# Placing three batches' rows in the expert table on GpSimd instead of VectorE, with the rank matmuls six chunks later

**Trace summary.** The page is one execution under the profiler, slowest core; times in us unless marked ns, Lnnn a source line. Parts: engine busy times, 40 slices in busy tenths (PEclk is TensorE's granted clock), DMA queues, the critical chain, the costliest instruction groups (busy, mean ns, idle before and its releaser), DMA issues.

```text
span 345.2 us, 6147 instructions
## 1 busy us (share of the span) xinstructions
PE 310.9 (90%) x1961; PEld 141.2 (41%) x1962; DVE 221.3 (64%) x620; ACT 157.4 (46%) x351; POOL 137.0 (40%) x169
## 2 busy tenths in 40 slices
PE   6887999998999989899989999999998759999992
PEld 2432332343244433244342344342256425666661
DVE  7836685887477779986877876757557902433331
ACT  1400035674376545456644466565553004555550
POOL 2037002333554633736513022423217732555653
PEclk9996657999899979999985599899999998999998
DMA  6168015744317805135421131003002342343310
GB/s 231 35 212 184 7 43 179 210 124 138 110 48 239 233 25 154 40 103 180 119 76 59 35 97 50 26 22 96 0 3 77 107 129 63 105 130 106 98 35 0
DMA packets 31766, 33.94 MB, mean 98 GB/s; under 512 B 4040, under 2 KB 25422, under 8 KB 31724
## 3 DMA queue, kind: packets, MB, share of 16 engines
q1 hardware_dynamic: 29976, 30.39, 30.1%
q0 software_dynamic: 1760, 3.16, 2.7%
HBM read 19.62 MB, written 14.51 MB: 99 GB/s over the span
## 4 chain that ended last, share of the span: by engine, by line
PE 67%; DVE 17%; DMA 5%; issue 4%; SPq 2%; POOL 2%; ACT 2%; POOLq 0%; DVEq 0%; ACTq 0%
PE b L475 13%; PE ot L533 11%; PE a L679 8%; DVE mx L885 6%; PE a L458 5%; PE p L482 3%; PE b L458 3%; PE p L510 2%; PE b L688 2%; PE b L697 2%; PE ot L697 2%; PE a L454 2%; PE p L520 2%; PE a L559 2%; PE p L546 1%
## 5 line engine op out<-in xcount | busy, mean ns | idle before, releaser
L744 ACT ACTIVATE pt<-b 128x512 f32<-128x512 f32 (+1 forms) x192 | 98.2, 529 | 94.1 <-PE b L475 93.2
L885 DVE TENSOR_REDUCE mx<-a 128x1 f32<-128x512 f32 (+3 forms) x128 | 75.8, 602 | 36.9 <-PE a L458 35.4
L1335 POOL TENSOR_SCALAR_AFFINE_SELECT pt<-pt 128x512 f32<-128x512 f32 x64 | 40.7, 636 | 127.8 <-ACT pt L744 127.6
L475 PE MATMUL b<-qst,kst 54*128 54x128 bf16 (+3 forms) x256 | 72.0, 327 | 1.1 <-DMA qst<-m 0.8
L533 PE MATMUL ot<-pt,vaug 128*32 128x128 f32 (+3 forms) x512 | 54.2, 498 | 0.6 <-POOL pt L1335 0.6
L454 PE MATMUL a<-kst,qst 48*128 48x512 bf16 (+3 forms) x160 | 50.6, 350 | 2.3 <-DMA kst<-k_scr 2.1
L885 DVE TENSOR_REDUCE mx<-b 128x1 f32<-128x512 f32 (+1 forms) x64 | 37.4, 585 | 16.8 <-PE b L458 16.2
L475 PEld LDWEIGHTS b<-qst,kst 54*128 54x128 bf16 x256 | 18.9, 95 | 62.0 <-ACT pt L744 29.5
L1398 POOL DMA_INDIRECT out<-pt x31 | 30.1, 970 | 31.1 <-DVE pt L1244 30.8
L1236 DVE TENSOR_TENSOR pt<-a,pt 128x256 f32<-128x256 f32 x31 | 13.1, 424 | 41.9 <-ACT pt L837 41.9
L679 PE MATMUL a<-wgu_sb,pt 128*128 x62 | 33.7, 627 | 0.0
(11 more groups left out here) (172 smaller groups left out, 459.0 us busy)
## 6 DMA issues: line engine op xcount, KB each, us to landing
wgu_sb<-in_w_gu SPq DMA_DIRECT2D x16, 256.0 KB, 3.3
pt<-rows_scr SPq DMA_DIRECT2D x31, 128.5 KB, 2.1
rows_scr<-zrow SPq DMA_DIRECT2D x7, 514.0 KB, 4.2
qst<-q_scr SPq DMA_DIRECT2D x32, 96.0 KB, 2.7
kst<-k_scr SPq DMA_DIRECT2D x32, 96.0 KB, 3.0
wdn_sb<-in_w_dn SPq DMA_DIRECT2D x16, 128.0 KB, 3.3
q_scr<-parts SPq DMA_DIRECT2D x4, 384.0 KB, 2.6
k_scr<-parts SPq DMA_DIRECT2D x4, 384.0 KB, 3.2
```

The source lines that it names most:

```text
L475: mm = pe.matmul(to[:, j * w:(j + 1) * w], kst[rows_z, slot_, kt * P:(kt + 1) * P], qst[rows_z, slot_, kt * P:S], start=True, stop=True, t ...
L744: nc.scalar.activation(pt[:, u % 2, off:off + n * w], b_ring[c % len(b_ring)][:, 0:n * w], ACT.Exp, scale=SCALE).then_inc(b_read, 1)
L885: nc.vector.tensor_reduce(mx[:, u % 2, block_, h0:h0 + n], a_ring[c % len(a_ring)][:, 0:n * w].rearrange("p (j w) -> p j w", j=n), AX.X, A ...
L1335: nc.gpsimd.affine_select(out=v, in_=v, pattern=[[0, HU], [1, P]], compare_op=ALU.is_ge, fill=fill, base=0, channel_multiplier=-1).then_in ...
```

**Old kernel.**

| | us |
|---|---|
| median of three runs (lowest, highest) | 346.8 (345.18, 352.28) |
| profiled execution, its own time | 346.94 |
| profiled execution, span | 345.2 |
| TensorE busy | 310.9 (90%) |
| VectorE busy | 221.3 (64%) |
| ScalarE busy | 157.4 (46%) |
| GpSimd busy | 137.0 (40%) |
| chain that ended last: TensorE, VectorE, GpSimd | 67%, 17%, 2% |

**Task.**

```python
x = x + attn(layernorm(x), Wq, Wk, Wv, Wo)          # causal, rotary, softmax
h = layernorm(x)
logits = h @ w_router.T
mask   = one_hot(top_k(logits, 1))
scores = sigmoid(logits) * mask
gate, up = split(einsum('eth,ehf->etf', scores.T[:, :, None] * h, gate_up_proj))
expert_out = einsum('etf,efh->eth', up * silu(gate), down_proj)
shared = (silu(h @ w_gate.T) * (h @ w_up.T)) @ w_down.T
x = x + shared + expert_out.sum(axis=0)
```

**Modification.** For batches 0 to 2, VectorE only copies the ranks from PSUM to a new tile `ranks`, behind chunk 10 of group 2, and the rank matmuls stand behind chunk 9 instead of chunk 3. GpSimd runs the placing in two pieces, both in group 3: `place_rows` ahead of its first select, `keep_books` ahead of its last. What VectorE did in one instruction (a comparison, a reduction over 16 experts, a multiply with a subtract) is two to four instructions there. The scale of the expert rows moves to GpSimd too, and `expert_rows` moves from ahead of the third select of group 2 to behind it; ScalarE's tanh moves from chunk 2 to chunk 7. The last batch is still placed by VectorE in the tail.

```diff
@@ -95,7 +95,7 @@
     if g == 1 and b > 0:
         out += [(8, "xn2t", b - 1), (10, "logits", b - 1)]
     if g == 2 and b > 0:
-        out += [(3, "rank", b - 1)]
+        out += [(9, "rank", b - 1)]
     if u >= U - 2:
 
         k0 = (u - (U - 2)) * (EARLY // 2)
...
@@ -805,7 +810,7 @@
 
                         if min(after + 1, NC - 1) == i:
                             task(name, arg)
-                    if g == 2 and b > 0 and i == 2:
+                    if g == 2 and b > 0 and i == 7:
                         half_tanh(b - 1)
             for name, arg in TAIL:
                 if name == "silu":
@@ -1006,8 +1011,9 @@
                 dve.wait_ge(p1_full, p1("logits", b) + 1)
                 dve.wait_ge(c_loaded, 48)
                 nc.vector.tensor_copy(lg[:, :, :], p1_bank[:, 0:TB * NE].rearrange("p (t e) -> p t e", e=NE)
-                                      ).then_inc(p1_read, 1)
-                dve.wait_ge(p1_read, p1("logits", b) + 1)
+                                      ).then_inc(lg_ready, 1)
+                dve.wait_ge(lg_ready, b + 1)
+                dve.sem_inc(p1_read, 1)
                 if b > 0:
                     dve.wait_ge(tanh_ready, b)
                 nc.vector.tensor_reduce(mx4[:, :], lg[:, :, :], AX.X, ALU.max).then_inc(mx4_ready, 1)
@@ -1021,6 +1027,16 @@
                                         c4[:, :].unsqueeze(2).broadcast_to([P, TB, NE]),
                                         ALU.is_equal).then_inc(onehot_ready, 1)
 
+            def take_ranks(b):
+
+                dve.wait_ge(p1_full, p1("rank", b) + 1)
+                if b > 0:
+                    dve.wait_ge(place_done, b)
+                nc.vector.tensor_copy(ranks[:, :, :], p1_bank[:, 0:(TB + 1) * NE].rearrange("p (t e) -> p t e", e=NE)
+                                      ).then_inc(ranks_ready, 1)
+                dve.wait_ge(ranks_ready, b + 1)
+                dve.sem_inc(p1_read, 1)
+
             place_mark = [0]
 
             def place(b, part):
@@ -1032,8 +1048,7 @@
 
                 if part == 0:
                     dve.wait_ge(p1_full, p1("rank", b) + 1)
-                    if b == 0:
-                        dve.wait_ge(books_cleared, 6)
+                    dve.wait_ge(place_done, LAST)
                     r = p1_bank[:, 0:(TB + 1) * NE].rearrange("p (t e) -> p t e", e=NE)
                     nc.vector.tensor_tensor(rk[:, :, :], r[:, 0:TB, :], over_tiles(start), ALU.add)
                     nc.vector.tensor_tensor(past[:, :, :], r[:, 0:TB, :], over_tiles(room), ALU.is_ge)
@@ -1075,28 +1090,12 @@
                     ins = nc.vector.tensor_tensor(cmpt[:, :, :], ends[0:1, :].unsqueeze(1).broadcast_to([1, NT, NE]),
                                                   tile_row.unsqueeze(2).broadcast_to([1, NT, NE]), ALU.is_le)
                 elif part == 10:
-                    ins = nc.vector.tensor_reduce(exps[:, :] if b else expf[:, :], cmpt[:, :, :], AX.X, ALU.add)
-                    if b > 0:
-                        link(ins)
-                        ins = nc.vector.tensor_tensor(expf[:, :], expf[:, :], exps[:, :], ALU.add)
-                    if b == LAST:
-                        link(ins)
-                        link(nc.vector.tensor_copy(expi[:, :], expf[:, :]))
-                        nc.vector.tensor_scalar(expi[:, :], expi[:, :], NE - 1, None,
-                                                ALU.bitwise_and).then_inc(experts_ready, 1)
-                        return
-                elif part == 11:
-
-                    nc.vector.tensor_copy(end_row[:, :], ends[:, NE - 1:NE])
-                    nc.vector.tensor_copy(tiles[:, :], tiles_new[:, :])
-                    ins = nc.vector.tensor_scalar(grown[:, :], added[:, :], 0.0, None, ALU.is_gt)
-                elif part == 12:
-                    link(nc.vector.tensor_tensor(grown[:, :], grown[:, :], dshift[:, :], ALU.mult))
-                    ins = nc.vector.tensor_tensor(shift[:, :], shift[:, :], grown[:, :], ALU.add)
-                elif part == 13:
-                    nc.vector.tensor_tensor(start[:, :], count[:, :], shift[:, :], ALU.add)
-                    ins = nc.vector.scalar_tensor_tensor(out=room[:, :], in0=tiles_new[:, :], scalar=float(P),
-                                                         in1=count[:, :], op0=ALU.mult, op1=ALU.subtract)
+                    link(nc.vector.tensor_reduce(exps[:, :], cmpt[:, :, :], AX.X, ALU.add))
+                    link(nc.vector.tensor_tensor(expf[:, :], expf[:, :], exps[:, :], ALU.add))
+                    link(nc.vector.tensor_copy(expi[:, :], expf[:, :]))
+                    nc.vector.tensor_scalar(expi[:, :], expi[:, :], NE - 1, None,
+                                            ALU.bitwise_and).then_inc(experts_ready, 1)
+                    return
                 place_mark[0] = mark(ins)
 
             def expert_scale(b):
@@ -1163,6 +1162,8 @@
                             residual(arg)
                         elif name == "logits":
                             route(arg)
+                        elif name == "rank":
+                            take_ranks(arg)
                         elif name == "early":
                             dve.wait_ge(early_full, arg + 1)
                             if arg == 0:
@@ -1175,12 +1176,6 @@
                         if i == 0:
                             dve.wait_ge(p1_read, p1("wo", b - 1) + 1)
                         ln_stats(b - 1, 1, i)
-                    if g == 2 and b > 0 and 4 <= i < 11:
-                        place(b - 1, i - 4)
-                    if g == 3 and b > 0 and i < 7:
-                        place(b - 1, i + 7)
-                    if g == 2 and b > 0 and i == 5:
-                        expert_scale(b - 1)
                     if g == 1 and b + 2 < B and i in (7, 8):
                         ln_stats(b + 2, 0, i - 7)
             for name, arg in TAIL:
@@ -1300,6 +1295,86 @@
                                         sg4[:, :].unsqueeze(2).broadcast_to([P, TB, E]),
                                         ALU.mult).then_inc(rows_ready, 1)
 
+            marks = [0]
+
+            def mark(ins):
+
+                marks[0] += 1
+                ins.then_inc(p_chain, 1)
+                return marks[0]
+
+            def after(n):
+                pool.wait_ge(p_chain, n)
+
+            def link(ins):
+                after(mark(ins))
+
+            def fold(out, v):
+
+                n = NE // 2
+                while n > 1:
+                    link(nc.gpsimd.tensor_tensor(v[:, :, 0:n], v[:, :, 0:n], v[:, :, n:2 * n], ALU.add))
+                    n //= 2
+                return nc.gpsimd.tensor_tensor(out, v[:, :, 0:1], v[:, :, 1:2], ALU.add)
+
+            def expert_scale(b):
+
+                pool.wait_ge(tanh_ready, b + 1)
+                if b > 0:
+                    pool.wait_ge(rows_ready, b)
+                nc.gpsimd.tensor_scalar(sg4[:, :], th[:, :], 0.5, 0.5, ALU.mult, ALU.add).then_inc(sg4_ready, 1)
+
+            def place_rows(b):
+
+
+                def over_tiles(v):
+                    return v[:, :].unsqueeze(1).broadcast_to([P, TB, NE])
+
+                pool.wait_ge(ranks_ready, b + 1)
+                if b == 0:
+                    pool.wait_ge(books_cleared, 6)
+                nc.gpsimd.tensor_tensor(rk[:, :, :], ranks[:, 0:TB, :], over_tiles(start), ALU.add)
+                link(nc.gpsimd.tensor_tensor(past[:, :, :], ranks[:, 0:TB, :], over_tiles(room), ALU.subtract))
+                nc.gpsimd.tensor_scalar(past[:, :, :], past[:, :, :], 0.0, None, ALU.is_ge)
+                link(nc.gpsimd.tensor_tensor(count[:, :], ranks[:, TB, :], count[:, :], ALU.add))
+                link(nc.gpsimd.tensor_tensor(pair[:, :, :], count[:, :].unsqueeze(2).broadcast_to([P, NE, NE]),
+                                             full.unsqueeze(1).broadcast_to([P, NE, NE]), ALU.subtract))
+                link(nc.gpsimd.tensor_scalar(pair[:, :, :], pair[:, :, :], 0.0, None, ALU.is_gt))
+                link(fold(tiles_new[:, :].unsqueeze(2), pair))
+                link(nc.gpsimd.tensor_tensor(added[:, :], tiles_new[:, :], tiles[:, :], ALU.subtract))
+                link(nc.gpsimd.tensor_tensor(pair[:, :, :], added[:, :].unsqueeze(1).broadcast_to([P, NE, NE]),
+                                             upto, ALU.mult))
+                link(fold(ends[:, :].unsqueeze(2), pair))
+                link(nc.gpsimd.tensor_scalar(ends[:, :], ends[:, :], end_row[:, 0:1], None, ALU.add))
+                nc.gpsimd.tensor_scalar(grown[:, :], tiles_new[:, :], -float(P), None, ALU.mult)
+                link(nc.gpsimd.tensor_scalar(room[:, :], tiles_new[:, :], float(P), None, ALU.mult))
+                nc.gpsimd.tensor_tensor(room[:, :], room[:, :], count[:, :], ALU.subtract)
+                link(nc.gpsimd.tensor_tensor(shift_new[:, :], grown[:, :], ends[:, :], ALU.add))
+                link(nc.gpsimd.tensor_tensor(dshift[:, :], shift_new[:, :], shift[:, :], ALU.subtract))
```

(36 more changed lines are left out.)

**Predicted.** TensorE and VectorE were taken to share the end in units 6/7, 10/11 and 14/15. First batch -1, second -2.5, unit 15's tail +5: about +1.5 us, to 348 us, 8 times in 10 between 340 and 357.

**Outcome.**

| | before | changed |
|---|---|---|
| median of 10 runs each, us (lowest, highest) | 349.6 (345.18, 354.44) | 377.9 (375.0, 381.19) |
| profiled span, us | 345.2 | 377.0 |

The account below looks back on a forecast made before the run.

Parts of the forecast that it names:

- What the change gives back: Units 6, 7, 10 and 11: up to about 5 us back in the first pair, 7 to 8 us in the second.
- The mechanism of the loss: Next unit's first and last selects: GpSimd pays for placing in program order, so TensorE waits there for masked probabilities.
- The price of the placing: GpSimd: about 7.7 us for 30 instructions ahead of the first select, 4.5 us of books ahead of the last.
- The dependent step: GpSimd's placing: 0.07 us added for each dependent step.
- The waits left over: Unit border, GpSimd free 3 to 5 us: TensorE waits 2 to 3 us at first value product, 1.5 to 2 at last.
- The two waits of a unit add up: Unit 15: first select slips from 242.4 to about 248, last from 249.65 to about 254.6; tail 5 us later.
- The clock behind a wait: Rank bank: after TensorE's second stand, 1.21 us, half speed from 181 to 199 us, all removed.

**Why the prediction was wrong.**

The forecast was 348 us, between 340 and 357; the changed kernel took 377.9 us against 349.6. The main cause: GpSimd runs its program in order, and 17.4 to 17.8 us of placing for each of three batches stand in it directly ahead of two selects whose output TensorE needs next. TensorE stood 32.0 us for those selects, at six value products. With the placing left out (the rows of batches 0 to 2 then stand in token order) and all else as in the changed kernel the time was 335.9 us; with the same placing instructions dealt out in pieces behind the selects it was 342.4 us, with a wait of 0.7 us. So it is neither GpSimd's work as such nor the later rank that costs, but the two long blocks ahead of the selects.

Point by point:

- **What the change gives back: the sum right, its parts less so.** The prediction counted on 12 to 13 us in the units around the placing, about 5 in units 6 and 7 and 7 to 8 in units 10 and 11, because TensorE no longer stands for VectorE's reading of the rank bank and VectorE is relieved. Over the stretch from unit 5's second value product to unit 15's last, the kernel before took 133.7 us and the one with the change but without GpSimd's placing 121.1 us: 12.6 us. Units 6 and 7 gave back 3.5 us, all of it in unit 6 (unit 7 went from 16.5 to 16.8 us, although the prediction had read placing instructions in its chain of waits), and units 10 and 11 gave back 8.7; that the sum fits is in part luck. The split by cause was not foreseen: with the rank matmuls six chunks later and VectorE's placing, still there, behind them, half of it came back (127.4 us there, 343.3 in all). Units 6 and 10 became as short by that as by the whole change (11.8 and 11.0 us, from 15.6 and 15.0). In the kernel before TensorE had no idle time in these two units but the two stands (14.0 us busy and 1.55 standing; 13.8 and 1.21). The rest of their length was slower matmuls, at a mean granted clock of 0.78 and 0.75, where this run had 1.00 in both. As VectorE's placing moved together with the rank, no run shows which of the two moves kept the clock up.
- **The mechanism of the loss: right.** The prediction named the selects behind the placing in GpSimd's order, at the first and the last value product.
- **The price of the placing: the step that failed first.** It was estimated at 7.7 us ahead of the first select and 4.5 us ahead of the last, from a 512-element operation and a 16-element iota; it measured 11.5 and 5.9 to 6.3 us. The iota (0.16 us), from which 0.13 us was put on 16 elements, is no model of an addition of 16 elements (0.22 us), 64 elements took 0.32 us instead of 0.21, and the comparison of 256 elements took 0.86 us instead of 0.56. Over three batches GpSimd spent some 16 us more on the placing than was estimated. The dependent step was right (0.07 us estimated, 0.07 to 0.08 in the trace). The Trainium skill, page "GPSIMD Engine Reference", section 3.1, tells of two software hops to dispatch each instruction on this engine and of a join of all eight cores at its end; the trace fits a cost for each instruction that hardly depends on its size, 0.20 us for 4 elements and 0.22 for 16.
- **The waits left over: the second step.** The prediction let the placing fit 3 to 5 us of idle time and left 2 to 3 us of waiting at the first value product and 1.5 to 2 us at the last. Measured: 5.88 and 2.20 us in unit 7, 7.94 and 2.10 us in unit 11, 7.77 and 6.14 us in unit 15. The idle time was about right. In unit 11 the placing began at 195.1 us and TensorE was ready for its first value product at 199.3 us; of those 4.2 us the select itself takes 0.6, so 3.6 us were free for 11.5 us of work (3.7 us in unit 15, 5.6 in unit 7). Even the estimated 7.7 us would have left 4 us of waiting there: less 3 to 5 they leave 2.7 to 4.7, and not 2 to 3.
- **The two waits of a unit add up.** For unit 15 the prediction let the first select slip by 5.6 us and the last by 5, and charged 5 us once. But TensorE also issues in order: while it stands at the first value product it writes no scores (none in the 7.8 us up to 267.62 us), ScalarE's exponentials come later, and GpSimd reaches the books later (its third select waited 2.29 us for ScalarE although GpSimd was far behind). So the interval up to unit 15's second value product grew from 10.5 to 20.3 us and the last one from 2.2 to 7.8, 15.4 us in place of 5.
- **The clock behind a wait was left out.** The prediction gave back half speed after the old stands and charged none after the new ones. Behind the waits of 7.94 and 7.77 us in units 11 and 15 the first value product took 1.93 us, against 1.06 and 1.07 in the kernel without placing; from 207.2 to 220.0 us the granted clock was 0.50 of full speed, 1.2 GHz. In unit 7 that product took 1.94 us without the placing too. Between 192.7 and 228.8 us, around units 11 and 12, the granted clock was 0.67 in the changed kernel, as the row of that stretch shows (busy us and count of each engine, then clock, DMA share and GB/s):

```profile
192.70:228.80 36.10, 25.90 (x185) 9.75 (x186) 16.30 (x38) 14.51 (x30) 21.08 (x53) 0.67 0.15 46
```

Without the placing it was 0.97 over 121 to 250 us. GpSimd's blocks cost 160.2 - 121.1 = 39.1 us over the whole stretch. The waits for selects are 31.4 us of them (32.0, less the 0.6 without placing), and TensorE's busy time for the same matmuls rose by 8.5 us, from 116.6 us at a mean clock of 0.97 to 125.1 us at 0.85; its other idle time fell by 0.8.

The sum was thus a gain of 12.6 us as forecast, against a loss of 39.1 us where about 14 us had been charged. The spans differ by 31.8 us and not by the 26.5 us of this stretch, because the profiled run of the kernel before was 4.4 us ahead of that of the changed kernel before the change acts (116.7 against 121.1 us at unit 5's second value product; the profiled runs of the three kernels tried stood at 119.3 to 119.9), and 0.9 us came behind.

**What to carry to other kernels.**

Before work moves to an engine that looks idle, find the next instruction of that engine that somebody waits for, and compare the length of the moved block with the time until that instruction is due: a 40% busy engine had 3.6 us free where 11.5 us were put. Price the block by its smallest instructions, measured on the same kind of operation. If the block is longer than the gap, deal it out behind the instructions that others wait for: the same 17 us of work for each batch then cost TensorE 0.7 us of waiting in the units and some 6 us behind the last one, and the change was about 2% faster than the kernel before instead of 8% slower.

**What was not expected of the hardware.**

- On GpSimd the comparison of one tile with a constant is dearer than the addition or subtraction of two tiles: 862 against 620 ns for 256 elements, 1445 against 1016 ns for 496. The Trainium skill, page "GPSIMD Engine Reference", section 4.1, has element-wise operations with two inputs about twice as slow on GpSimd as on VectorE, and those with one input at roughly line rate. For this comparison, which has one input, the trace shows a time above that of two inputs, and the measurement decides. The cast of 512 elements, also one input, took 610 ns against 1041 ns for two inputs, and does agree.
- Moving the small rank matmuls six chunks on, with VectorE's placing behind them, took about 2% off the kernel (343.3 us, ratio 0.980, 0.970 to 0.991). In the kernel before, each of the two stands of TensorE of 1.2 to 1.6 us was followed by 7 to 20 us in which it was busy without a gap at about half its clock (the stretch; busy us and count of TensorE, its weight loads, VectorE, ScalarE and GpSimd; then granted clock, DMA share and GB/s):

```profile
124.90:131.90 7.00, 6.99 (x38) 2.80 (x40) 4.37 (x10) 2.18 (x5) 1.87 (x3) 0.55 0.22 70
...
179.40:186.50 7.10, 7.10 (x37) 2.34 (x37) 4.47 (x11) 2.83 (x6) 1.83 (x3) 0.50 0.16 54
186.50:199.60 13.10, 13.10 (x75) 3.82 (x74) 11.14 (x37) 5.64 (x12) 1.83 (x4) 0.51 0.12 36
```

With the move both stands were gone, and unit 10's matmuls took 11.0 us of busy time instead of 13.8. That a stand this short brings the clock down is not shown by itself: VectorE's placing moved too, and the moved kernel still has first value products at half speed, 1.93 us in units 9 and 13, with no wait over 0.41 us in the few us ahead of them.
